# The normalisation's factor moved from VectorE's gate multiplication into its accumulation of the projected rows

## The diff under test

VectorE's gate multiplication loses the factor and becomes a `tensor_tensor`; it waits for the end of the squares (`sq_done`), which read y, in place of the factor (`rs_done`). The accumulation becomes a `scalar_tensor_tensor` that multiplies p_ou by the factor and adds sacc; it waits for the factor too. GpSimd waits until the accumulation of two steps ago has read rs before it writes that buffer.

```diff
@@ gpsimd, slot
                     low_piece(it, i)
+                if kind != "first":
+                    plain_wait(pool, half_ok, 1, sacc_done, u)
                 plain_wait(pool, half_ok, 1, sq_done, u + 2)
                 pool.tensor_scalar(ve[:, r:r + 1], ss[:, r:r + 1], 1.0 / 512, EPS, ALU.mult, ALU.add).then_inc(ve_done, 1)
                 pool.wait_ge(ve_done, u + 2)
@@ vector, add_out
                 dve.wait_ge(d_done, v + 2)
                 dve.wait_ge(sacc_done, v + 1)
-                dve.tensor_tensor(sacc[:, s, :], sacc[:, s, :], p_ou[:], ALU.add).then_inc(sacc_done, 1)
+                plain_wait(dve, eye_ld, 16, rs_done, v + 2)
+                dve.scalar_tensor_tensor(out=sacc[:, s, :], in0=p_ou[:], scalar=rs[:, s % 2:s % 2 + 1], in1=sacc[:, s, :],
+                                         op0=ALU.mult, op1=ALU.add).then_inc(sacc_done, 1)
@@ vector, slot
-                dve.wait_ge(rs_done, u + 2)
+                dve.wait_ge(sq_done, u + 2)
                 dve.wait_ge(sg_done, u + 2)
-                dve.scalar_tensor_tensor(out=y[:, r, :], in0=y[:, r, :], scalar=rs[:, r:r + 1], in1=sg[:, s % 4, :],
-                                         op0=ALU.mult, op1=ALU.mult).then_inc(yn_done, 1)
+                dve.tensor_tensor(y[:, r, :], y[:, r, :], sg[:, s % 4, :], ALU.mult).then_inc(yn_done, 1)
```

## The computation

```python
xBC  = silu(conv4(xn @ Wx) + bias)            # x, B, C
y    = scan(dA, dt * x, B, C) + x * D
yg   = y.reshape(B, L, G, GROUP_SIZE)         # 8 groups of 512
var  = mean(yg * yg, axis=-1)
yn   = (yg * rsqrt(var + EPS)) * norm_weight * silu(gate)
out  = einsum('bli,di->bld', yn, out_proj_w)  # the sum runs over all groups
```

## The kernel as it stood

| | |
|---|---|
| time, median of 3 | 2926.01 us (2926.0 to 2929.1) |
| profiled execution | 2928.92 us, span 2927.1 us |
| TensorE busy, whole span | 2590.2 us (88%) |
| VectorE busy | 2060.9 us (70%) |
| ScalarE busy | 1414.1 us (48%) |
| GpSimd busy | 1596.2 us (55%) |
| from 600 to 1000 us of the span: TensorE, VectorE, ScalarE, GpSimd busy | 376.31, 353.27, 248.54, 318.39 us |
| granted TensorE clock in that stretch | 0.99 |

### Profiler output for the unedited kernel

The page is one execution under the profiler, slowest core; times in us unless marked ns, Lnnn a source line. Parts: engine busy times, 40 slices in busy tenths (PEclk is TensorE's granted clock), DMA queues, the critical chain, the costliest instruction groups (busy, mean ns, idle before and its releaser), DMA issues. The chain is left out here.

```text
span 2927.1 us, 42261 instructions
## 1 busy us (share of the span) xinstructions
PE 2590.2 (88%) x12424; PEld 2066.3 (71%) x12424; DVE 2060.9 (70%) x2576; ACT 1414.1 (48%) x2402; POOL 1596.2 (55%) x1268
## 2 busy tenths in 40 slices
PE   5479999999999999999999999999879999646998
PEld 5257777777777777777777777777668888545776
DVE  5468898988989888898888988889723222384323
ACT  3236666666666665666666666666622111112111
POOL 1148778787787877788787787877800000020000
PEclk9889999999999999999999999999989999757999
DMA  5455543334453346543335433434242221334221
GB/s 179 127 94 67 81 78 80 73 65 78 79 82 72 64 114 123 80 73 73 79 73 81 71 71 76 78 79 66 45 138 66 69 72 44 103 119 138 70 59 52
DMA packets 280128, 243.94 MB, mean 83 GB/s; under 512 B 24801, under 2 KB 215777, under 8 KB 279857
## 3 DMA queue, kind: packets, MB, share of 16 engines
q1 hardware_dynamic: 280048, 242.93, 37.9%
HBM read 201.06 MB, written 41.81 MB: 83 GB/s over the span
## 5 line engine op out<-in xcount | busy, mean ns | idle before, releaser
L653 POOL TENSOR_TENSOR m_q_acc<-m_q_acc,m_q_mask 128x576 f32<-128x576 f32 x448 | 684.2, 1527 | 322.6 <-ACT m_q_mask L906 275.9
L60 PE MATMUL m_p_in<-m_xn,m_wx 128*128 128x512 f32 x2304 | 565.0, 397 | 50.0 <-DVE m_cv L705 25.8
L60 PEld LDWEIGHTS m_p_in<-m_xn,m_wx 128*128 128x128 f32 x2304 | 428.0, 189 | 146.0 <-DVE m_cv L705 28.5
L705 DVE SCALAR_TENSOR_TENSOR m_cv<-m_p_in,m_cp,m_cv 128x511 f32<-128x511 f32 (+2 forms) x576 | 425.0, 742 | 47.0 <-ACT m_cv L868 33.4
L60 PE MATMUL m_p_ou<-m_ow,m_yt 128*128 128x512 f32 x1536 | 412.4, 420 | 11.4 <-DVE m_yt L733 6.1
L60 PE MATMUL m_p_gate<-m_wg,m_xn 128*128 128x512 f32 x1536 | 377.2, 394 | 5.8 <-ACT m_sg L880 5.8
L901 ACT ACTIVATE m_q_mask<-m_q_w 128x576 f32<-128x576 f32 x448 | 302.5, 675 | 137.7 <-POOL m_q_acc L653 74.9
L60 PEld LDWEIGHTS m_p_ou<-m_ow,m_yt 128*128 128x128 f32 x1536 | 296.6, 200 | 78.3 <-issue 7.4
L714 DVE TENSOR_TENSOR_SCAN m_dec<-m_dab,m_eye 128x1024 f32<-128x1024 f32 x128 | 338.9, 2648 | 0.0
L60 PEld LDWEIGHTS m_p_gate<-m_wg,m_xn 128*128 128x128 f32 x1536 | 285.8, 189 | 68.5 <-ACT m_sg L880 9.8
L906 ACT ACTIVATE m_q_mask<-m_q_mask 128x576 f32<-128x576 f32 x448 | 307.0, 685 | 14.2
(11 more groups left out here) (187 smaller groups left out, 4349.8 us busy)
## 6 DMA issues: line engine op xcount, KB each, us to landing
m_dab<-dat SPq DMA_DIRECT2D x128, 512.0 KB, 14.7
m_raw<-in_wx_dram SPq DMA_DIRECT2D x90, 256.0 KB, 5.2
m_raw<-in_ow_dram SPq DMA_DIRECT2D x64, 256.5 KB, 8.0
xnt<-n_xh SPq DMA_DIRECT2D x32, 512.0 KB, 2.9
m_raw<-in_wg_dram SPq DMA_DIRECT2D x62, 256.0 KB, 3.5
m_q_w<-in_w_dram SPq DMA_DIRECT2D x32, 288.0 KB, 6.4
dq<-m_q_res SPq DMA_DIRECT2D x32, 288.0 KB, 6.1
m_xn<-xnt SPq DMA_DIRECT2D x16, 512.0 KB, 10.4
```

The lines of the kernel that those rows point to most:

```text
L60: last = pe.matmul(out, stat(a, k), mov(b, k), start=(n == 0), stop=(n == 3 * kt - 1))
L653: pool.tensor_tensor(q_acc[:], q_acc[:], q_mask[:, j % 2, :, :], ALU.subtract).then_inc(q_add, 1)
L705: dve.scalar_tensor_tensor(out=cv[:, b, j, d:SEQ], in0=p_in[j % 2][:, 0:SEQ - d], scalar=cp[:, j, 3 - d:4 - d], in1=cv[:, b, j, d:SEQ], op ...
```

## A guess before measuring

TensorE was taken to bound the scan phase, most often waiting for VectorE. VectorE's 8.6 us more, less at best 6.4 us, made net 2 to 9 us; a quarter, 0.5 to 2 us, gave 2927.5 us, range 2921 to 2935.

## On the chip

About level: a run takes 0.21% more time than it did.

The changed kernel takes 2934.98 us in the median of 12 runs (2930.37 to 2939.41), against 2928.58 us for the kernel before in its 12 (2926.0 to 2932.98): a ratio of 1.0021, with a 95% interval of 1.0012 to 1.0030. It is slower by about 6 us. The time lies inside the forecast range, 0.02 us under its upper end of 2935.

The account below looks back on a forecast made before the run.

Parts of the forecast that it names:

- The wait for the factor is worth nothing: VectorE's gate: losing its wait for GpSimd's factor saves almost nothing, one idle of 1.1 us in 128 steps.
- The accumulation becomes about 67 ns longer: VectorE's accumulation: 676 ns becomes 743 ns in three-operand form with a PSUM operand, 8.6 us over 128 steps.
- The gate gains at best 50 ns each: VectorE's gate: two-operand form on SBUF operands gains nothing sure, at best about 50 ns, 6.4 us over 128 steps.
- Only a quarter of VectorE's delay reaches the end: VectorE to TensorE: with some 12% idle on VectorE, a quarter of 2 to 9 us reaches TensorE, 0.5 to 2 us.
- The two terms that I counted: VectorE: accumulation 8.6 us longer, gate at best 6.4 us shorter, net 2 to 9 us.
- The added waits are hidden: VectorE and GpSimd queues: new waits are for events long past, their register work hides behind instructions of 0.7 us and more.
- the way to "slower" that I named: VectorE and GpSimd queues: added waits and registers not hidden, some 0.1 us a step, 2937 us; slower by over 0.2%: 0.22.
- No change within 0.2% as the likeliest case: Whole kernel: time stays within 0.2%, chance 0.68, against 0.10 for faster and 0.22 for slower.

## Afterwards

### Why the prediction came out at the upper end of its range

The main cause of the measured outcome: the changed kernel is 0.21% slower (0.12 to 0.30%) because VectorE's accumulation of the projected rows now reads its factor from a 128x1 tile in SBUF, which makes it 741 ns long in place of 676 in each of 128 steps, 8.3 us in all. Giving the kernel before that one instruction, with a column of ones, made it 2935.2 us against 2929.3 before (0.17% slower, 0.08 to 0.26%). Giving the changed kernel a constant in its place brought it to 2927.1 us, 8.5 us less by the two ratios to the kernel before.

- **The wait for the factor is worth nothing: right.** Before, VectorE waited once in 128 steps for it, 1.1 us. The removed wait could give no more.

- **The accumulation becomes about 67 ns longer: right in size, wrong in its reason.** It grew by 65 ns, 8.3 us in 128. I took 743 ns from the convolution taps and called it the price of a three-operand form with a PSUM operand. Those taps read their coefficient from a column in SBUF too, so that row could not tell the two apart. With a constant in the same form the instruction lasted 678 ns, and with the column 739 (medians). The second multiplication is nearly free; the read factor costs some 60 ns per instruction. The Trainium skill, "VectorE: DVE Perf Modes", section "Scalar operands", names exactly these two kinds, an immediate and a [P, 1] operand that is read per partition. The traces here agree that they are two kinds, and give the difference in price.

- **The gate gains at best 50 ns each: right, with a reason that I only half saw.** At its fastest it fell from 742 to 683 ns, the same 60 ns that the accumulation took on. But its median stayed (1038 and 1043 ns), and its mean fell by 20 ns. Which gates gain is seen when each is sorted by what GpSimd does during it, in the kernel before and in the one with the two-operand gate alone. In either, 48 of the 128 gates meet no GpSimd instruction; they last 742 to 748 ns with the factor and 682 to 687 without. The other 80 overlap one, and their median is 1305 ns with the factor and 1304 without. The Trainium skill, "SBUF — State Buffer", section "Who interferes with whom", says that a VectorE instruction with two SBUF inputs contends with a GpSimd instruction that reads SBUF. The traces agree: the 48 gates without GpSimd last 746 ns in the median and the 80 with it 1305, while the accumulation, with one input in PSUM, overlaps GpSimd's work as well and stays between 672 and 687 ns in all its 128 instances before. So the multiplication was moved from an instruction where its 60 ns are hidden five times in eight to one where they never are. Why they are hidden, whether the factor is read while the gate waits for its turn, is not shown; no run takes GpSimd's work away.

- **Only a quarter of VectorE's delay reaches the end: this step failed.** I reasoned from VectorE's average idle time, 12%, and took 2 to 9 us of net delay, so 0.5 to 2 us at the end. The two terms that I counted came to 8.3 us more and 2.5 us less, 5.8 us; a quarter is 1.5 us, and the kernel lost 6 us (3.5 to 8.8 by the ratio). Part of the gap is the term left out, below: VectorE's instructions grew by 10.9 us from 200 to 2100 us. A quarter of that is still only 2.7 us; the loss is more than half of it. With the column of ones alone VectorE grew by some 12.5 us (8.3 by the accumulation, 4 by the addition to xd) and the kernel by 5.9 us in the medians, 5.0 us by the ratio (2.3 to 7.6): a share of 0.4 to 0.5, whose own interval does not exclude a quarter.

  Why the share is larger is read from the traces and not isolated by a run. VectorE's idle time lies in more than 150 single waits, such as 54.5 us in 33 waits for ScalarE's transposed rows and 44.5 us in 15 for GpSimd, and between them are stretches without slack. Between 619 and 640 us of the kernel before VectorE was busy for 20.4 of 21 us, and there TensorE waited 1.57 us for its convolution taps. I take it that a delay made in such a stretch moves everything behind it, the later waits too.

- **The term left out.** The addition to xd, which follows the accumulation on VectorE and feeds the next step's y, is unchanged itself. It grew by 53 ns a piece in the changed kernel (mean 1181 to 1234 ns). It goes with the long accumulation: in the five kernels with a short one its mean is 1178 to 1201 ns and its median 746 to 779, in the three with the column 1226 to 1234 and 893 to 1245. So 25 to 56 ns a piece, about 2 to 5 us of VectorE's growth, are this. VectorE arrives there some 60 ns later and may meet more of GpSimd's work; that reason is not shown, nor how much of the growth reaches the end.

- **The added waits are hidden: right.** Alone in the kernel before they left it at 2926.2 us against 2929.1 (ratio 0.9984 to 1.0002). So the way to "slower" that I named, waits and registers not hidden, is not the one that happened. The changed instructions with the waits of before took 2933.9 us.

- **No change within 0.2% as the likeliest case, at 0.68: too confident, and the time inside the range by luck.** The centre, 2927.5 us, was 1.5 us above 2926.0, the median of the three runs that I had of before; that median lay 2.6 us below the later one, 2928.6. Measured on the twelve, the loss is 6 us and sits on the 0.2% line, with the interval on both sides of it. The time, 2934.98 us, is 0.02 us inside the bound of 2935, where the sum had led to at most 2928.

What stays open: the column of ones alone costs 5.0 us and the short gate alone gives back 3.5 us (0.9 to 6.2), which adds up to 1.5 us, while the two changed instructions together lose 4.7 us with the waits of before and 6.1 us with the changed ones. Each ratio is uncertain by 2.6 us, so the runs cannot tell whether the two halves add.

### What to carry to other kernels

Before a factor is moved from one VectorE instruction to another, look at how long each lasts at its minimum and at its median: while it was held up by GpSimd, the gate here carried the factor's 60 ns for nothing; the accumulation, which is never held up, paid them each time. A constant in a three-operand instruction and a column read from SBUF are priced apart (3 ns and 64 ns over the plain addition here), so a neighbour's duration is a price only if its operands are of the same kinds. And an engine's average idle time does not say what share of a delay is absorbed: look in the timeline whether it is idle in the stretch that feeds the bounding engine. Look also at neighbours that the change does not touch.

### What the hardware showed that I had not expected

The factor's column costs some 60 ns in an instruction of 128x512, the one size measured here. For the accumulation the medians of 128 are 675 ns without a factor, 678 with a constant and 739 with a column. For the gate, while GpSimd does nothing, it is 742 to 748 ns with the column and 682 to 687 without. In the 80 gates of 128 that overlap a GpSimd instruction the column costs nothing that shows: median 1305 and 1304 ns. And an untouched instruction two places further on became some 25 to 56 ns longer in the mean in each kernel with the long accumulation.
